# Attention with relative positions: raw products one tile earlier, two subtractions on ScalarE, probability products in two groups

## The edit

The four raw products and their copies stand behind tiles 1 to 4 in place of 2 to 5. The copy of the transposed maximum stands before the exponentials of step 1. The subtractions of the maximum for tiles 6 and 7 are done by ScalarE at steps 3 and 4, counted on a semaphore of their own. The four groups of probability products of a unit are issued two by two, behind natural tiles 2 and 6 of slot u+2; the copy of their result moves from step 5 to 6, the final transposes and the division from 6 to 7.

```diff
--- before.py
+++ after.py
@@ -482,7 +482,7 @@
         nat_done, near_done, far_done = sem("nat_done"), sem("near_done"), sem("far_done")
         m_step, m_done, mT_done, m_copied, m_rows = (sem(n) for n in ("m_step", "m_done", "mT_done", "m_copied", "m_rows"))
         xb_done = sem("xb_done")
-        m_hat_done, sub_done = sem("m_hat_done"), sem("sub_done")
+        m_hat_done, sub_done, sub_act = sem("m_hat_done"), sem("sub_done"), sem("sub_act")
         t_done, exp_done = sem("t_done"), sem("exp_done")
         pv_done, pv_copied = sem("pv_done"), sem("pv_copied")
         finT_done, fin_step, fin_done = sem("finT_done"), sem("fin_step"), sem("fin_done")
@@ -525,16 +525,19 @@
             return (u, (2 * i, 2 * i + 1)) if unit(u) else (u, ())
 
 
-        PV_AT = {7: (1, 0), 1: (2, 1), 3: (2, 2), 5: (2, 3)}
-
-        PVS_AT, FIN_AT = 5, 6
+        PV_AT = {2: (2, (0, 1)), 6: (2, (2, 3))}
+
+        PVS_AT, FIN_AT = 6, 7
 
         MT_AT = 1
-        RAW_AT = {2: 0, 3: 1, 4: 2, 5: 3}
+        RAW_AT = {1: 0, 2: 1, 3: 2, 4: 3}
 
         EARLY = SLOTS_BEFORE
 
-        SUB_AT = {0: (0, 1), 1: (2, 3), 2: (4, 5), 3: (6, 7)}
+        SUB_AT = {0: (0, 1), 1: (2, 3), 2: (4, 5)}
+
+        SUB_ACT = {3: 6, 4: 7}
+        ON_DVE = NT - len(SUB_ACT)
 
         block = ctx.enter_context(nc.Block())
 
@@ -717,7 +720,9 @@
 
                     pe.wait_ge(raw_copied, 4 * EARLY)
 
-                pe.wait_ge(sub_done, NT * u + min(NT, kt + 2))
+                pe.wait_ge(sub_done, ON_DVE * u + min(ON_DVE, kt + 2))
+                if kt + 2 > ON_DVE:
+                    pe.wait_ge(sub_act, (NT - ON_DVE) * u + min(NT, kt + 2) - ON_DVE)
                 o, q, k = tps[n % 2], qst[u % 4], kst[u % 4]
                 G = near[u % 2]
                 h0, h1 = half * QH, (half + 1) * QH
@@ -758,19 +763,20 @@
                     for n in tiles:
                         transposed(u, n)
                     if t in PV_AT:
-                        lag, g = PV_AT[t]
+                        lag, groups = PV_AT[t]
                         u = s - lag
                         if unit(u):
-                            pe.wait_ge(exp_done, 16 * u + 4 * g + 4)
-                            if g == 0:
+                            pe.wait_ge(exp_done, 16 * u + 4 * groups[-1] + 4)
+                            if groups[0] == 0:
                                 pe.wait_ge(v_set, u + 1)
-                            if g == 0 and u >= 1:
+                            if groups[0] == 0 and u >= 1:
 
                                 pe.wait_ge(pv_copied, u)
-                            for j in range(4):
-                                last = nc.tensor.matmul(pv[32 * j:32 * j + 32, :], vst[u % 2][:, 2 * g + j // 2, :],
-                                                        probs[:, 4 * g + j, :], start=g == 0, stop=g == 3)
-                            last.then_inc(pv_done, 1)
+                            for g in groups:
+                                for j in range(4):
+                                    last = nc.tensor.matmul(pv[32 * j:32 * j + 32, :], vst[u % 2][:, 2 * g + j // 2, :],
+                                                            probs[:, 4 * g + j, :], start=g == 0, stop=g == 3)
+                                last.then_inc(pv_done, 1)
                     if t == FIN_AT and unit(s - 2):
 
                         u = s - 2
@@ -811,6 +817,16 @@
         def _(act):
             for s in slots():
                 for t in range(NT):
+                    if t == MT_AT and unit(s - 1):
+                        u = s - 1
+                        act.wait_ge(mT_done, u + 1)
+                        if u >= 1:
+
+                            act.wait_ge(m_rows, 16 * u)
+                        nc.scalar.activation(mrow[:], misc_b[0:2 * NT, 0:P], ACT.Copy).then_inc(m_copied, 1)
+                        act.wait_ge(m_copied, u + 1)
+                        act.dma_start(qst[u % 4][M_ROW:T_ROWS, :].rearrange("r (t c) -> r t c", c=P), mrow[:])\
+                            .then_inc(m_rows, 16)
                     u, tiles = t_tiles(s, t)
                     for n in tiles:
                         g = 16 * u + n
@@ -825,16 +841,12 @@
 
                             act.wait_ge(pv_done, 4 * (u - 1) + n // 4 + 1)
                         nc.scalar.activation(probs[:, n, :], tps[n % 2][:], ACT.Exp, scale=SCALE).then_inc(exp_done, 1)
-                    if t == MT_AT and unit(s - 1):
-                        u = s - 1
-                        act.wait_ge(mT_done, u + 1)
-                        if u >= 1:
-
-                            act.wait_ge(m_rows, 16 * u)
-                        nc.scalar.activation(mrow[:], misc_b[0:2 * NT, 0:P], ACT.Copy).then_inc(m_copied, 1)
-                        act.wait_ge(m_copied, u + 1)
-                        act.dma_start(qst[u % 4][M_ROW:T_ROWS, :].rearrange("r (t c) -> r t c", c=P), mrow[:])\
-                            .then_inc(m_rows, 16)
+                    if t in SUB_ACT and unit(s - 1):
+                        u, i = s - 1, SUB_ACT[t]
+                        act.wait_ge(m_hat_done, u + 1)
+                        lo, hi = near_cols(i)
+                        g = near[u % 2][:, i, lo - (i - 1) * P:hi - (i - 1) * P]
+                        nc.scalar.activation(g, g, ACT.Identity, bias=m_hat[:, i:i + 1]).then_inc(sub_act, 1)
                     if t == PVS_AT and unit(s - 2):
                         u = s - 2
                         act.wait_ge(pv_done, 4 * u + 4)
@@ -935,6 +947,8 @@
                     nc.vector.scalar_tensor_tensor(out=mparts[:, 1, :], in0=mx[:], scalar=-1.0, in1=mparts[:, 0, :],
                                                    op0=ALU.mult, op1=ALU.subtract).then_inc(m_done, 1)
                     v.wait_ge(m_done, s + 1)
+                    if s >= 1:
+                        v.wait_ge(sub_act, (NT - ON_DVE) * s)
 
                     nc.vector.tensor_tensor(m_hat[:], mparts[:, 0, :], mparts[:, 1, :], ALU.add).then_inc(m_hat_done, 1)
```

## The program it belongs to

```python
Q = _heads(x @ Wq.T + bq); K = _heads(x @ Wk.T + bk); V = _heads(x @ Wv.T + bv)
rel_pos = jnp.clip(rel + 64, 0, 127)
p2c_pos = jnp.clip(-rel + 64, 0, 127)
scores = jnp.einsum('bhqd,bhkd->bhqk', Q, K) * scale
c2p = take_along_axis(einsum('bhqd,shd->bhqs', Q, pos_key) * scale, rel_pos)
p2c = swapaxes(take_along_axis(einsum('bhkd,shd->bhks', K, pos_query) * scale, p2c_pos), -1, -2)
probs = jax.nn.softmax(scores + c2p + p2c, axis=-1)
ctx = jnp.einsum('bhqk,bhkd->bhqd', probs, V)
```

## Baseline

| | before |
|---|---|
| time, median of three runs | 811.95 us (808.68 to 814.42) |
| profiled execution: time | 814.49 us |
| profiled execution: span | 812.8 us |
| PE, DVE, ACT, POOL busy | 725.4, 637.2, 489.9, 402.6 us |
| mean granted TensorE clock | 0.958 |

### Profiler output for the unedited kernel

How to read it: one execution, slowest core, us unless ns; L and a number is a source line. 1 busy time by engine, 2 the same in 40 slices (tenths; PEclk the granted TensorE clock), 3 DMA queues, 4 the chain that set the end, 5 groups by cost and what they waited for, 6 DMA issues and landing times. The chain is left out here.

```text
span 812.8 us, 17568 instructions
## 1 busy us (share of the span) xinstructions
PE 725.4 (89%) x5638; PEld 502.1 (62%) x5701; DVE 637.2 (78%) x1613; ACT 489.9 (60%) x906; POOL 402.6 (50%) x684
## 2 busy tenths in 40 slices
PE   6346799999999999999999999999886889999995
PEld 3235566666666666666666666665535758989884
DVE  4835899999999998999999999999916485565565
ACT  5521377666776676767766776676563664455563
POOL 8356557765677566756775677564201820000004
PEclk9759899999999999999999999999997699999999
DMA  6668788768877787778777877786006000000001
GB/s 184 152 201 264 221 240 249 209 210 232 255 209 214 225 251 217 216 216 250 226 215 214 246 234 209 216 245 215 2 1 159 8 0 1 2 2 1 1 1 52
DMA packets 166857, 131.27 MB, mean 162 GB/s; under 512 B 13408, under 2 KB 156384, under 8 KB 166768
## 3 DMA queue, kind: packets, MB, share of 16 engines
q1 hardware_dynamic: 165936, 129.68, 53.9%
q0 software_dynamic: 256, 0.33, 0.2%
q10 hardware_dynamic: 576, 0.13, 0.1%
HBM read 89.02 MB, written 40.83 MB: 160 GB/s over the span
## 5 line engine op out<-in xcount | busy, mean ns | idle before, releaser
L827 ACT ACTIVATE probs<-tps 128x512 f32<-128x512 f32 x512 | 278.4, 595 | 136.3 <-PE tps L735 77.8
L914 DVE TENSOR_REDUCE st<-nat 128x1 f32<-128x640 f32 (+1 forms) x256 | 217.4, 849 | 0.0
L654 POOL TENSOR_SCALAR fix<-cmask,raw 128x128 f32<-128x128 f32 x248 | 95.0, 401 | 167.2 <-ACT raw L853 167.2
L689 PE MATMUL nat<-kst,qst 126*128 126x192 bf16 (+7 forms) x1056 | 155.6, 271 | 21.1 <-DVE st L914 12.0
L910 DVE CUSTOM_DVE_ANT_0 near<-nat,skew 128x384 f32<-128x384 f32 (+1 forms) x256 | 131.5, 514 | 43.4 <-PE nat L702 23.6
L658 POOL TENSOR_TENSOR raw<-raw,fix 128x1024 f32<-128x1024 f32 x62 | 146.4, 2361 | 5.2
L771 PE MATMUL pv<-probs,vst 128*32 128x512 f32 x1024 | 137.2, 608 | 4.9 <-ACT probs L827 0.8
L925 DVE TENSOR_SCALAR near<-near,m_hat 128x384 f32<-128x384 f32 (+1 forms) x256 | 130.5, 551 | 0.0
L735 PE MATMUL tps<-ident,near 128*128 128x128 f32 x704 | 130.3, 274 | 0.0
L689 PEld LDWEIGHTS nat<-kst,qst 126*128 126x128 bf16 x1056 | 78.1, 97 | 82.6 <-issue 73.5
L728 PE MATMUL tps<-qst,kst 128*128 128x512 bf16 (+3 forms) x449 | 123.3, 297 | 3.6 <-ACT probs L827 1.0
(11 more groups left out here) (189 smaller groups left out, 957.2 us busy)
## 6 DMA issues: line engine op xcount, KB each, us to landing
skew_ring<-raw SPq DMA_DIRECT2D x64, 512.0 KB, 3.8
skew<-skew_ring SPq DMA_DIRECT2D x32, 1024.0 KB, 6.7
pskew<-skew_ring SPq DMA_DIRECT2D x64, 512.0 KB, 5.8
kst<-kparts SPq DMA_DIRECT2D x32, 96.0 KB
skew_ring<-zeros SPq DMA_DIRECT2D x1, 2048.0 KB
kst<-kparts SPq DMA_DIRECT2D x32, 64.0 KB
qparts<-probs SPq DMA_DIRECT2D x6, 256.0 KB, 3.2
kparts<-probs SPq DMA_DIRECT2D x6, 256.0 KB, 4.3
```

The costliest lines, as they stand in the source:

```text
L654: last = nc.gpsimd.tensor_scalar(fix[:, t, :], mask[:], r[:, kind, t, col:col + 1], 0.0, ALU.mult, ALU.add)
L689: nc.tensor.matmul(o[:, at:at + c1 - c0], q[0:M_ROW, t * P:(t + 1) * P], k[0:M_ROW, side, c0:c1], start=at // QH not in started, stop=Fals ...
L827: nc.scalar.activation(probs[:, n, :], tps[n % 2][:], ACT.Exp, scale=SCALE).then_inc(exp_done, 1)
L914: nc.vector.reduce_max(st[:, t, 1:2], nat[t % 2][:, hi - lo:T], AX_X).then_inc(far_done, 1)
```

## On the chip

The edit cost 13.7% of the run time.

The changed kernel takes 924.23 us (median of four runs, 922.05 to 927.01) against 813.18 us for the kernel before in runs of the same chip: a ratio of 1.137, 95% interval 1.134 to 1.140, or 111 us more. A slot is now 20.29 us long; the one of the earlier trace rows was 16.23. The stretch of the experts behind the attention is unchanged (TensorE busy 172.7 us in it both times).

What follows compares the result with a forecast made beforehand. TensorE, busy 15.73 of 16.23 us per slot, was taken to bound the kernel. Per slot 0.6 us removed and 0.8 us added left 0.2 us more, 6 us in all: 817 us, range 796 to 836.

Steps and rivals of the forecast that it cites:

- The disturbed pair of subtractions: Behind natural tile 0, VectorE's first pair of subtractions, 2.12 us under GpSimd's subtraction against 0.74 undisturbed, would stay held.
- ScalarE's chain: Behind tiles 3 to 5, ScalarE would have 5.3 us of work in a row, making TensorE wait about 0.8 us per slot.
- The other side of its sum: Per slot, 0.6 us removed: at best TensorE's 0.50 us of idle time, plus perhaps 0.1 us from merged products.
- The gain from merging: On TensorE, merging the probability products, 1.07 us a group, would save perhaps 0.1 us per slot.

## Looking back

### Why the prediction was wrong

The prediction was 817 us with 796 to 836; the measured time is 924 us. The main cause of the loss is an addition of eight columns on VectorE (`m_hat`, the sum of the two parts of the row maximum). It has both operands in SBUF and now starts 0.16 us after a 2.35 us subtraction on GpSimd, which holds it until it ends: 2.2 us in place of about 0.3, at the one place in the slot where TensorE has no other work. With that addition written as a reduction of one operand, and nothing else altered, the changed kernel took 833.4 us in place of 924.2. So 91 of the 111 us hang on it: directly the 2.2 us for which TensorE idles in nearly every slot, and behind them the clock. TensorE's waits for the buffers of natural tiles fell with it by 52 us (62.8 to 10.4, the last three slots left out), and the clock is worth 35 us by a run of its own, told below: 87 together.

**The disturbed pair of subtractions.** The prediction counted on the pair of subtractions behind natural tile 0 to be held by GpSimd's subtraction as before. It saw that GpSimd's second half would wait for the products that end behind tile 6 (the trace: 2.23 us of waiting ahead of its copy of V), and it knew that this GpSimd subtraction holds a VectorE operation, 2.12 us against 0.74. The step that failed is the next one: "stays disturbed", that is, the same operation is held for the same time at no new cost. The pair now takes 0.67 us and is not held at all. The change also moved the division from step 6 to 7, right ahead of the maximum's chain, and the starts turned over. Counted from natural tile 7, GpSimd's subtraction went from 3.89 to 3.26 us and `m_hat` from 3.15 to 3.42 us. The operation held was no longer one behind tile 0 but one ahead of it. The prediction looked at one operation that the subtraction met, not at the others near it: the start of `m_hat`, 0.74 us ahead of the subtraction in that slot, was in the trace of the kernel before but not among its rows. Whether the later division alone turns the order over was not tried.

**What covers a held operation.** The prediction counted the products of one unit as the same work wherever they stand. With the products back in four groups, and the rest of the change kept, an operation of the maximum's chain is held as well (1.55 us), yet TensorE idles 0.26 us in a slot of 16.06, and one run gave 805.4 us. The groups of 1.06 us behind tiles 7 and 1 lie over the delay: VectorE began on tile 0 there 4.63 us behind the start of tile 7, and TensorE didn't wait. With the two double groups and a third buffer for V it began 4.14 us behind it, sooner, and TensorE waited 0.49 us. With the double groups behind tiles 2 and 6, TensorE has only the two natural buffers to run ahead in. That the cover makes this difference is read from the timelines; it was not tried by itself. The grouping and its later division, put alone into the kernel before, took 904.0 us (ratio 1.111), so they are sufficient by themselves; with the raw products put back the kernel took 936.1 us, so their move is not the cause.

**The clock, which the prediction left out.** Behind the 2.2 us without work the granted clock is, in the slot looked at, 0.54 over the next double group, between the levels of 2.4 and 1.2 GHz and mostly at the lower, and the group takes 3.48 us, against 1.93 us for the one behind tile 6 of the same slot. Filling the idle time with products that nobody reads gave 1.92 us and 889.3 us in all: 35 us, or a third of the loss, are the clock's. In the changed kernel itself three of 27 slots had the same idle time and kept a clock of 1.00; they took 18.65 us against some 20.3 for the others, 1.6 us less. Why these kept it is open. The Trainium skill says under "TensorE: Matmul & The Clock Gate", Part 1, that the throttled state is the default and "activity releases the throttle"; the trace agrees as far as that goes, with 0.54 behind the idle time in the slot looked at and 1.00 once it is filled.

**ScalarE's chain.** The prediction named this as the cost, about 0.8 us per slot behind tiles 3 to 5. It is real but smaller. With the addition freed, TensorE's waits for ScalarE that the kernel before doesn't have come to 15.4 us in the attention (9.4 for a raw copy, 6.0 for exponentials), about 0.5 us in a slot. A subtraction on ScalarE took 0.57 us, where the prediction put 0.45. The other side of its sum did not come: it took off 0.6 us per slot of TensorE's waits for natural buffers, and these came to 10.4 us, against 11.5 in the kernel before. So a slot of this kernel is 16.83 us, 0.43 us of idle time and 0.17 us of busy time above the slot before, and the kernel is 22 us over the one before (833.4 against 811.8), not 6. That loss sat beside one four times as large. Both terms hang on the grouping: with the four groups back TensorE's waits for natural buffers were 1.7 us and those for a raw copy 0.5 us.

**The gain from merging.** A double group takes 1.92 us where two single ones take 2 x 1.07: about 0.2 us for a double group and 0.4 us in a slot, where the forecast was 0.1. It didn't show in the sum: with the addition freed TensorE's busy time in a slot is 15.90 us, against 15.73 before. Why it did not fall was not tried.

Why one operand instead of two frees the addition: the Trainium skill states under "SBUF — State Buffer", Who interferes with whom, that VectorE and GpSimd share one pair of ports, that an instruction of VectorE with two inputs in SBUF contends with one of GpSimd that reads SBUF, and that on this chip a reduction never does. The runs agree: beneath GpSimd's subtraction the two-input addition took 2.22 us and ended 0.03 us after it, a two-input operation earlier in the same chain 1.55 us, the division's multiplication 0.83 us, and the reduction 0.17 us. Two inputs are not the only case, though: the pair of subtractions of the maximum, which reads one tile and a column, took 2.12 us in the kernel before against 0.74 undisturbed. Had the prediction asked of every operation of VectorE that can be held which GpSimd subtraction it falls under after the change, it could have found the collision.

### What to carry to other kernels

When two engines are known to hold each other up in a schedule, write down the start of the long operation and of each candidate it can hold, before and after the change, from a common anchor; a margin of 0.74 us was used up here by one reordering. Ask then what the tensor engine has left to do while the held operation waits, because work spread out over the slot can cover such a delay. A small operation on a critical chain is worth writing in a form that isn't held, here a reduction over a short axis in place of an addition of two tiles.

### What was not expected of the hardware

- A 128x8 addition was held for the full length of a GpSimd instruction that began 0.16 us before it, while operations that read PSUM and one SBUF operand ran on beneath the same kind of instruction (`near` at its usual 0.54 to 0.56 us beneath the first GpSimd subtraction of a slot).
- GpSimd's short operations hold the addition a little too: in the kernel before, `m_hat` took 0.31 us beneath them and 0.17 us in the last two slots, where GpSimd had none of this work.
- 2.2 us of TensorE idle time, once per slot of 20 us, were followed by a lowered clock in most slots (0.54 in the stretch shown) and in a few by none; with waits of 0.49 us at the same place (the third V buffer) it was 0.99 in the mean over the attention.
- Adding ten 128x512 products per slot made the kernel 35 us faster (924.2 to 889.3 us).
